# One transformer block for 64 images on one core: the token rows kept in place in h, the first patches on two banks, and part of the splitting moved between engines

## The chip, the core and the metric

The kernel runs on one core of one Trainium2 chip. The metric is the device time of one execution in microseconds. The kernel before takes 345.2 us (median of 3 runs, 344.67 to 348.42). The profiled execution took 343.51 us.

## What is computed

64 images of 3 x 96 x 96 pixels are cut into 36 patches each. A patch of 768 values is projected to 256 features (`L0_tok_W`), bias and position are added, and a class token is put in front, so each image has 37 tokens. On them runs one block:

```python
    h = _L0_tok_ref(x, L0_tok_W, L0_tok_b)
    h = jnp.concatenate([jnp.broadcast_to(cls_tok, (h.shape[0], 1, h.shape[2])), h], axis=1)
    h = h + _L0_attn_ref(_layernorm(h, axis=-1), L0_attn_W_key, L0_attn_W_query, L0_attn_W_value, L0_attn_W_proj)
    h = h + _L0_ffn_ref(_layernorm(h, axis=-1), L0_ffn_weight, L0_ffn_bias)
    return h
```

The attention is causal, with 16 heads of 16 features and a projection behind it. `_L0_ffn_ref` rounds its input and its weight to fp8 with one scale for the whole tensor, so it can start only when the largest value of all images is known.

## The kernel before, in words

Three images (111 token rows) make a group. There are 22 groups, numbered g; the last has one image. The first pass (steps i = -4 to 23) does everything up to the second layernorm, the second pass does the fp8 layer for pairs of groups. All orders are written out by hand: each engine has a function `step(i, q)`, called for every i, and semaphores join the engines. In step i the engines work on groups around i: patches of i+2 and i+3, keys and queries of i+1, softmax of i, weighted values, division and output projection of i-1, second layernorm of i-2. Keys, queries and layernorms are made for two groups at a time, so an even step and the odd step behind it make one round; "a pair" below means such a round.

To keep fp32 accuracy, each operand of a matmul is split in a high part (rounded by ScalarE, `x_high`, `ln_high`, `attn_high`, `probs_high`; or VectorE, `q_high`, `k_high`) and a low part, the difference (`x_low`, `q_low`, `probs_low` on GpSimd; `ln_low`, `attn_low`, `k_low` on VectorE).

What the change touches, for one group:
- `patches` (TensorE, 18 matmuls of 256 columns, L353, those of group 0 in another order at L366) writes bank 2. `tokens` (VectorE, L914) adds the row terms and writes a small tile `tok`; `token_statistics` takes mean and variance and copies `tok` to `h` (L921). Since bank 2 is shared, the patches of an odd group wait until `tokens` of the group before is done.
- `layernorm` (ScalarE, L620) and `turn_layernorms` (TensorE, L332) into bank 0; `copy_layernorms` (ScalarE, L633) and `low_layernorms` (VectorE, L900); then `keys` and `queries` (L395) and `values` (L423).
- `copy_queries` (ScalarE, L641 and L643), `round_queries` (VectorE, L942), `low_queries` (GpSimd, L811), `split_keys` (VectorE, L931 to L936).
- `plain_scores` (L490, L495) into two score tiles, b = 0 and 1; `maxima` (VectorE, L955); `turn_max` (L339); `high_max` and `low_max` (VectorE, L888, L893); `shifted_scores` (L453, L460); `exponentials` (ScalarE, L671, twice for each b); `low_probs` (GpSimd, L826). Plain scores of the next group use the same tiles, so each b of them waits for the exponentials of that b.
- `weighted_values` (L384), `sum_parts` (VectorE, L995), `invert_sums` (L1001), `divide` (VectorE, L1008), `turn_attention` (L431), `copy_attn_t` (ScalarE, L658), `low_attention` (VectorE, L906), `output_projection` (L474), `add_attention` (VectorE, L965, into `tok[SECOND]`, copied to `h` at L973).

`keep_busy` (L503) multiplies zeros where TensorE would wait. SyncE issues all loads from one queue in the order in which they are written.

## Time and profile before

| | us |
|---|---|
| median of 3 runs | 345.2 |
| profiled execution | 343.51 |
| its span | 341.7 |
| TensorE busy | 294.5 (86%) |
| VectorE busy | 263.7 (77%) |
| GpSimd busy | 222.2 (65%) |
| ScalarE busy | 164.8 (48%) |

The span is the time from the first to the last instruction. Busy times of TensorE are an upper bound, since the matmuls overlap and their ends are modelled. The first pass ends near 299 us, the second one fills the rest. In the slices of the page TensorE is at eight or nine tenths from the second slice to the end of the first pass, and its granted clock is full but for a few slices.

### The profile page before, as it was taken

To read this page: it belongs to the slowest core of one execution; us is meant where nothing else is said; L and a number is where in the kernel's file an instruction comes from. 1 tells how busy PE (TensorE), PEld (TensorE's weight loads), DVE (VectorE), ACT (ScalarE), POOL (GpSimd) and SP (SyncE) were. 2 spreads that over 40 slices of the span, in tenths; PEclk is the share of its full clock that TensorE was granted. 3 is DMA by queue.
4 is the path that set the end of the run, shared out by engine and by line. 5 is a ranking of instruction groups with operands and counts; after the bars stand their busy time and mean duration, and the time that the engine had idled before them with its cause. 6 is when DMAs were issued, how large, how long until landed. Compare 5 with 4: busy or idle time off the path is not lost.

```text
span 341.7 us, 8125 instructions
## 1 busy us (share of the span) xinstructions
PE 294.5 (86%) x3060; PEld 238.2 (70%) x3060; DVE 263.7 (77%) x626; ACT 164.8 (48%) x276; POOL 222.2 (65%) x278
## 2 busy tenths in 40 slices
PE   6799988999999999989899899899999999535552
PEld 3677776798798789769688687787887776323331
DVE  2267599698698688697787886986986956679995
ACT  5337761644752763563655556547616633034420
POOL 8364857667858857957867777677577465225561
PEclk9699989989989899999999999999999999955555
DMA  7621030030020030020110200200000000001114
GB/s 243 210 56 37 3 81 3 0 82 2 3 82 2 0 82 3 8 76 2 42 40 2 66 16 3 82 2 3 0 4 2 2 0 2 3 0 51 55 53 124
DMA packets 7887, 13.03 MB, mean 38 GB/s; under 512 B 1309, under 2 KB 4138, under 8 KB 7850
## 3 DMA queue, kind: packets, MB, share of 16 engines
q1 hardware_dynamic: 7850, 12.53, 12.9%
q8 instruction: 24, 0.39, 0.5%
q14 instruction: 13, 0.11, 0.1%
HBM read 10.10 MB, written 2.42 MB: 37 GB/s over the span
## 4 chain that ended last, share of the span: by engine, by line
PE 67%; DVE 12%; issue 7%; POOL 6%; ACT 3%; DMA 3%; SPq 1%; POOLq 0%; DVEq 0%; ACTq 0%
PE bank L353 13%; PE scores L460 10%; PE scores L490 7%; PE scores L453 6%; PE bank L423 6%; PE scores L495 5%; PE bank L474 5%; PE bank L384 4%; PE bank L395 4%; POOL y_fp L865 4%; DMA row_pos_sb<-row_pos 3%; DVE row_max L955 3%; DVE weighted L995 2%; ACT probs_high L671 2%; PE bank L503 2%
## 5 line engine op out<-in xcount | busy, mean ns | idle before, releaser
L826 POOL TENSOR_TENSOR probs_low<-probs,probs_high 111x888 f16<-111x888 f32 (+1 forms) x44 | 80.5, 1841 | 7.8 <-ACT probs_high L671 7.8
L671 ACT ACTIVATE probs<-scores 111x888 f32<-111x888 f32 (+1 forms) x44 | 39.1, 889 | 16.9 <-PE scores L460 16.7
L955 DVE TENSOR_REDUCE row_max<-scores 111x8 f32<-111x888 f32 (+1 forms) x44 | 45.0, 1044 | 0.1
L811 POOL TENSOR_TENSOR q_low<-q_full,q_high 128x444 fp32r<-128x444 f32 x22 | 26.4, 1202 | 28.3 <-DVE q_high L942 28.3
L353 PE MATMUL bank<-w_tok_high,x_high 128*111 128x256 f32 (+1 forms) x126 | 37.4, 297 | 2.2 <-DVE tok L914 2.2
L671 ACT ACTIVATE probs_high<-scores 111x888 f16<-111x888 f32 (+1 forms) x44 | 39.1, 888 | 0.0
L787 POOL TENSOR_TENSOR var_eps<-mean_var,eps_col 111x1 f32<-111x1 f32 (+1 forms) x44 | 8.7, 197 | 46.8 <-DVE mean_var L976 24.5
L804 POOL TENSOR_TENSOR x_low<-x_sb,x_high 128x666 fp32r<-128x666 f32 (+1 forms) x22 | 35.8, 1628 | 1.6 <-ACT x_high L614 1.5
L353 PE MATMUL bank<-w_tok_low,x_high 128*111 128x256 f32 (+1 forms) x126 | 35.8, 285 | 0.0
L353 PE MATMUL bank<-w_tok_high,x_low 128*111 128x256 f32 (+1 forms) x126 | 35.7, 283 | 0.0
L995 DVE TENSOR_REDUCE weighted<-bank 111x68 f32<-111x204 f32 (+1 forms) x88 | 27.4, 362 | 4.3 <-PE bank L384 4.2
L490 PE MATMUL scores<-aux_keys_wide,aux_bf 40*111 40x444 bf16 (+1 forms) x88 | 25.5, 369 | 5.4 <-ACT probs_high L671 5.4
L789 POOL TENSOR_TENSOR rstd<-var_eps,minus_half 111x1 f32<-111x1 f32 (+1 forms) x44 | 26.4, 600 | 3.5
L658 ACT ACTIVATE attn_high<-bank 128x222 fp32r<-128x222 f32 (+1 forms) x22 | 7.8, 353 | 41.6 <-PE bank L431 41.6
L460 PE MATMUL scores<-q_high,k_high 32*111 32x222 f32 (+1 forms) x176 | 27.4, 307 | 0.0
L384 PE MATMUL bank<-v_parts,probs_high 111*128 111x51 bf16 (+1 forms) x352 | 25.5, 190 | 1.1 <-issue 0.5
L948 DVE TENSOR_TENSOR v_rest<-bank,v_parts 111x256 f32<-111x256 f32 (+1 forms) x22 | 9.3, 423 | 21.8 <-ACT v_parts L651 21.3
L865 POOL TENSOR_TENSOR y_fp<-y_sum,y_magic 111x512 bf16<-111x512 f32 x11 | 13.8, 1258 | 18.0 <-DVE y_sum L1161 18.0
L614 ACT ACTIVATE x_high<-x_sb 128x666 fp32r<-128x666 f32 (+1 forms) x22 | 16.1, 733 | 19.4 <-PE bank L353 17.2
L384 PEld LDWEIGHTS bank<-v_parts,probs_high 111*128 111x128 f16 (+1 forms) x352 | 21.2, 99 | 5.9 <-issue 2.9
L384 PE MATMUL bank<-v_parts,probs_low 111*128 111x51 bf16 (+1 forms) x352 | 25.0, 188 | 0.0
L453 PE MATMUL scores<-aux_bf,aux_keys_wide 104*128 104x111 bf16 x352 | 24.8, 213 | 0.0
(143 smaller groups left out, 857.4 us busy)
## 6 DMA issues: line engine op xcount, KB each, us to landing
x_sb<-x_groups SPq DMA_DIRECT2D x22, 333.0 KB, 3.0
out<-h SPq DMA_DIRECT2D x10, 192.0 KB
w_tok_sb<-w_tok SPq DMA_DIRECT2D x2, 384.0 KB, 4.3
out<-h SPq DMA_DIRECT2D x10, 30.0 KB
w_q_sb<-w_q SPq DMA_DIRECT2D x1, 256.0 KB, 4.7
w_k_sb<-w_k SPq DMA_DIRECT2D x1, 256.0 KB, 8.4
w_v_sb<-w_v SPq DMA_DIRECT2D x1, 256.0 KB, 8.8
w_ffn_sb<-w_ffn SPq DMA_DIRECT2D x1, 256.0 KB, 7.2
```

The costliest lines, as they stand in the source:

```text
L353: mm = pe.matmul(bank[2][0:n, 0:DIM], xs[:, c, 0:n], ws[:, c, :], start=(c == 0 and k == 0), stop=(c == CHUNKS - 1 and k == 2))
L384: mm = pe.matmul(bank[out_bank][:, at:at + PARTS * VW], part[b][0:n, s * ROWS:s * ROWS + WIDE], v_parts[p][0:n, head, :, :], start=(part i ...
L453: pe.matmul(scores[b][:, s // 4, (s % 4) * ROWS:(s % 4 + 1) * ROWS], aux_keys_wide[:, at:at + WIDE], aux_bf[:, :], start=(s % 4 == 0), sto ...
L460: mm = pe.matmul(heads_of(b, j, half, n), ks[r:r + 32, half, p, 0:n], qs[r:r + 32, p, half, :, :], start=False, stop=(half == 1 and k == 2 ...
L490: pe.matmul(scores[b][0:n, j, 0:4 * ROWS], aux_bf[MASK_ROW:AUX, 0:n], aux_keys_bf[MASK_ROW:AUX, 0:4, :], start=True, stop=False, skip_grou ...
L671: ins = act.activation(dst[:, :, 0:n].rearrange("p (j s) t -> p j s t", j=2), scores[b][0:n, :, 0:4 * ROWS].rearrange("p j (s t) -> p j s ...
L789: pool.tensor_tensor(rstd[q][0:n, :], var_eps[q][0:n, :], minus_half[0:n, :], ALU.pow).then_inc(ready, 1)
L804: pool.tensor_tensor(x_low[p][:, :, 0:n], x_sb[p][:, :, 0:n], x_high[p][:, :, 0:n].bitcast(F32), ALU.subtract).then_inc(x_low_ready, 1)
L826: pool.tensor_tensor(slots_of(probs_low, b, n), probs[0:n, part, 0:n], slots_of(probs_high, b, n), ALU.subtract).then_inc(probs_low_ready, 1)
L865: pool.tensor_tensor(y_fp8[p][:, :, :].rearrange("p g d -> p (g d)"), y_sum[p][:, :], y_magic[p][:, :], ALU.subtract).then_inc(y_rounded, 1)
L955: dve.tensor_reduce(row_max[0:n, b * 8:(b + 1) * 8].rearrange("p (j s) -> p j s", j=2), scores[b][0:n, :, 0:4 * ROWS].rearrange("p j (s t) ...
L995: ins = dve.tensor_reduce(dst[:, f], src[:, f * 4:(f + 1) * 4], AX_X, ALU.add)
```

## The change

- **h in place.** The tiles `tok` are gone. `tokens` and `add_attention` write the group's slice of `h` itself, statistics and layernorms read it there, and the four copies of each pair (L921, L973) are gone, with the waits on them.
- **Layernorms in bank 1.** `turn_layernorms` writes bank 1 instead of bank 0 and stands behind both parts of `plain_scores` instead of between them. The second half of the weighted values no longer waits for `ln_low`.
- **Queries.** ScalarE now rounds `q_high` (behind the exponentials), and the copies are split: `q_plain` first, then `attn_high`, then the two copies `q_full`. `plain_scores` waits only for `q_plain` and `k_parity`, and `k_parity` is made first of the four steps of `split_keys`.
- **VectorE's order.** `divide` is a scalar_tensor_tensor with a factor 1.0 instead of a tensor_tensor. In odd steps `low_attention` stands ahead of the statistics and the keys; in even steps the first maxima stand ahead of `v_rest`, and `ln_low` behind both maxima.
- **Layernorm and GpSimd.** ScalarE makes the second layernorm of a pair behind the second exponentials, not between the two. GpSimd takes `probs_low` ahead of both `q_low`.
- **The beginning.** The loads of the row terms stand ahead of the second patches, and the key weights ahead of the query weights. Groups 0 and 1 use banks 2 and 1; their low parts are made by VectorE; GpSimd zeroes `probs_low` later. ScalarE and VectorE have their own order for steps -2 and -1. Six and four of the `keep_busy` matmuls are gone, and the spreading of the fp8 weight's maximum stands behind the first plain scores.

```diff
-            sp.dma_start(x_sb[1][:, :, :], x[1]).then_inc(x_loaded[1], 16)
             sp.dma_start(row_add_sb[:, :], row_add).then_inc(row_terms_loaded, 16)
             sp.dma_start(row_pos_sb[:, :], row_pos).then_inc(row_terms_loaded, 16)
+            sp.dma_start(x_sb[1][:, :, :], x[1]).then_inc(x_loaded[1], 16)
...
-                sp.wait_ge(x_low_ready, g - 1)
+                if g < 4:
+                    sp.wait_ge(x_first_low_ready, g - 1)
+                else:
+                    sp.wait_ge(x_low_ready, g - 3)
...
-                wait(pe, attn_low_ready, g - 2)
+                wait(pe, h2_added, g - 2)
...
-                        mm = pe.transpose(bank[0][:, at:at + n], ln[e][0:n, c * 128:(c + 1) * 128], ident_sb[0:n, 0:n])
+                        mm = pe.transpose(bank[1][:, at:at + n], ln[e][0:n, c * 128:(c + 1) * 128], ident_sb[0:n, 0:n])
...
+            def first_patches(g, n):
+
+                high, low = x_high[g], x_low[g]
+                rows_first = [(high, w_tok_high), (low, w_tok_high), (high, w_tok_low)]
+                weights_first = [(high, w_tok_high), (high, w_tok_low), (low, w_tok_high)]
+                products = (rows_first, weights_first)[g]
+                pe.wait_ge(x_high_ready, g + 1)
+                for k, (xs, ws) in enumerate(products):
+                    if xs is low:
+                        pe.wait_ge(x_first_low_ready, g + 1)
                     for c in range(CHUNKS):
-                        if k != 1 and c % (CHUNKS // 2) == 0:
-                            pe.wait_ge(w_high_ready if k == 0 else w_low_ready, 1 + c // (CHUNKS // 2))
-                        mm = pe.matmul(bank[2][0:n, 0:DIM], xs[:, c, 0:n], ws[:, c, :],
+                        if g == 0 and xs is high and c % (CHUNKS // 2) == 0:
+                            pe.wait_ge(w_high_ready if ws is w_tok_high else w_low_ready, 1 + c // (CHUNKS // 2))
+                        mm = pe.matmul(bank[2 - g][0:n, 0:DIM], xs[:, c, 0:n], ws[:, c, :],
...
+                    elif g == 0:
+                        pe.wait_ge(scale_step, 1)
                     else:
-                        pe.wait_ge(ln_low_ready, groups(g + 3))
+                        pe.wait_ge(attn_low_ready, g)
...
-                pe.wait_ge(q_copied, g + 1)
-                pe.wait_ge(k_copied, g + 1)
+                pe.wait_ge(q_plain_ready, g + 1)
+                pe.wait_ge(k_parity_ready, g + 1)
                 for b in range(2):
-                    if b == 1 and p == 1 and runs(g, 1):
-                        turn_layernorms(g + 1)
...
+                if p == 1 and runs(g, 1):
+                    turn_layernorms(g + 1)
...
-                    if isinstance(i, int) and i == 0:
-                        keep_busy(bank[0], AWAIT_PATCHES)
...
-                    spread_amax(0, 128)
                     pe.wait_ge(masks_ready, 2)
-                    keep_busy(scores[1][:, 0, :], AWAIT_QUERIES)
                 if runs(i, 1):
                     plain_scores(i + 1, 1 - p)
+                if isinstance(i, int) and i == -1:
+                    spread_amax(0, 128)
...
+                act.activation(q_plain[:, :, :, :], both_halves(bank[1]), ACT.Copy).then_inc(q_plain_ready, 2)
+
+            def scale_queries(g):
+
                 wait(act, q_low_ready, g)
-                src = bank[1][:, 0:2 * HALVES * ROWS].rearrange("p (c e t) -> p c e t", c=2, e=2)
-                act.activation(q_plain[:, :, :, :], src, ACT.Copy)
...
+            def round_queries(g, pair):
+
+                act.wait_ge(q_copied, groups(g + 2))
+                wait(act, shifted_done, 2 * g - 4)
+                act.activation(q_high[pair][:, :, :, :, :], q_full[:, :, :, :, :], ACT.Copy).then_inc(q_high_ready, 2)
...
-                    if b == 0 and g % 2 == 0:
-                        pair_layernorms(g + 2)
-
-            def pair_layernorms(g):
-                for e in range(2):
-                    if g + e < GROUPS:
-                        layernorm(g + e, e)
...
+                    if g % 2 == 0 and g + 2 + b < GROUPS:
+                        layernorm(g + 2 + b, b)
 
             def step(i, q):
                 p = q % 2
+                if isinstance(i, int) and i == -2:
+                    layernorm(0, 0)
+                    round_weights(q_weights_loaded, w_q_sb, w_q_high, qk_weights_high)
+                    round_weights(v_weights_loaded, w_v_sb, w_v_high, v_weights_high)
+                    layernorm(1, 1)
+                    convert_masks()
+                    copy_layernorms(0)
+                    round_patches(2, 0)
+                    return
...
+                if p == 1 and runs(i, 1):
+                    scale_queries(i + 1)
...
+            pool.wait_ge(w_low_ready, 2)
+            for part in probs_low:
+                pool.memset(part[:, :], 0.0).then_inc(probs_zeroed, 1)
...
+                if runs(i, 0):
+                    low_probs(i)
                 if p == 1 and runs(i, 1):
                     low_queries(i + 1, (q + 1) % 4 // 2, 0)
-                if runs(i, 0):
-                    low_probs(i)
...
-                dve.tensor_tensor(tok[g % 2][0:n, :], bank[2][0:n, 0:DIM], row_add_sb[0:n, :], ALU.add).then_inc(h_added, 1)
+                dve.tensor_tensor(h_of(g), bank[1 if g == 1 else 2][0:n, 0:DIM], row_add_sb[0:n, :], ALU.add).then_inc(h_added, 1)
...
-                dve.bn_stats(stats[k][0:n, :], tok[k][0:n, :]).then_inc(stats_done, 1)
-                dve.tensor_copy(h[0:n, bass.ds(g, 1), :].rearrange("p g d -> p (g d)"), tok[k][0:n, :]).then_inc(h_kept, 1)
+                wait(dve, ln_ready, g - 1)
+                dve.bn_stats(stats[k][0:n, :], h_of(g)).then_inc(stats_done, 1)
...
+            def first_low_patches(g):
+                dve.wait_ge(x_high_ready, g + 1)
+                dve.tensor_tensor(x_low[g][:, :, :], x_sb[g][:, :, :], x_high[g][:, :, :].bitcast(F32),
+                                  ALU.subtract).then_inc(x_first_low_ready, 1)
...
-                dve.tensor_tensor(attn[0:n, :, :], weighted[0:n, :, 0:HEAD],
-                                  inv_sum[0:n, :].rearrange("p (h o) -> p h o", o=1).to_broadcast([n, HEADS, HEAD]),
-                                  ALU.mult).then_inc(attn_ready, 1)
+                dve.scalar_tensor_tensor(out=attn[0:n, :, :], in0=weighted[0:n, :, 0:HEAD], scalar=1.0,
+                                         in1=inv_sum[0:n, :].rearrange("p (h o) -> p h o", o=1).to_broadcast([n, HEADS, HEAD]),
+                                         op0=ALU.mult, op1=ALU.mult).then_inc(attn_ready, 1)
...
+                if isinstance(i, int) and i == -2:
+                    tokens(0)
+                    token_statistics(0)
+                    first_low_patches(1)
+                    low_part(w_k_sb, w_k_high, w_k_low, qk_weights_high, 1, qk_weights_ready)
+                    tokens(1)
+                    token_statistics(1)
+                    return
...
+                    if runs(i, -1):
+                        low_attention(i - 1)
                     if runs(i, -2):
                         second_statistics(i - 2)
                     if runs(i, 1):
                         split_keys(i + 1, (q + 1) % 4 // 2)
-                    if runs(i, -1):
-                        low_attention(i - 1)
-                    if runs(i, 1):
-                        round_queries(i + 1, (q + 1) % 4 // 2)
...
-                    rest_of_values(i + 1, 1 - p)
-                    maxima(i + 1, 0)
+                    if p == 0 or i < 0:
+                        maxima(i + 1, 0)
+                        rest_of_values(i + 1, 1 - p)
+                    else:
+                        rest_of_values(i + 1, 0)
+                        maxima(i + 1, 0)
+                    maxima(i + 1, 1)
                     if p == 0 and runs(i, 2):
                         low_layernorms(i + 2)
-                    maxima(i + 1, 1)
```

VectorE, one odd step of the first pass, from the division to the first maxima of the next group. Before:

```order
L1008 TENSOR_TENSOR attn<-weighted,inv_sum 111x256
L893 TENSOR_TENSOR aux_bf<-scores,aux_bf 16x111
L972 BN_STATS stats<-tok 111x6
L973 COPY h<-tok 111x256
L976 BN_AGGR mean_var<-stats 111x2
L931 CAST k_high<-bank 128x444
L933 TENSOR_SCALAR k_parity<-bank,parity_sb 128x2x2x111 x2
L936 TENSOR_TENSOR k_low<-bank,k_high 128x444
L906 TENSOR_TENSOR attn_low<-bank,attn_high 128x222
L942 CAST q_high<-q_full 128x888
```

Now:

```order
L1032 SCALAR_TENSOR_TENSOR attn<-weighted,inv_sum 111x256
L926 TENSOR_TENSOR aux_bf<-scores,aux_bf 16x111
L939 TENSOR_TENSOR attn_low<-bank,attn_high 128x222
L998 BN_STATS stats<-h 111x6
L1000 BN_AGGR mean_var<-stats 111x2
L968 TENSOR_SCALAR k_parity<-bank,parity_sb 128x2x2x111 x2
L971 CAST k_high<-bank 128x444
L973 TENSOR_TENSOR k_low<-bank,k_high 128x444
```

The copy and the rounding of the queries are gone, the division is another instruction, and `attn_low` stands ahead of all that follows the maxima.

ScalarE, one odd step. Before:

```order
L641 ACTIVATE q_plain<-bank 128x444
L643 ACTIVATE q_full<-bank,parity_sb 128x2x2x111 x2
L658 ACTIVATE attn_high<-bank 128x222
L671 ACTIVATE probs<-scores 111x888
L671 ACTIVATE probs_high<-scores 111x888
L671 ACTIVATE probs<-scores 111x888
L671 ACTIVATE probs_high<-scores 111x888
L651 ACTIVATE v_parts<-bank 111x16x16
L626 ACTIVATE v_parts<-v_rest 111x16x16
```

Now:

```order
L649 ACTIVATE q_plain<-bank 128x444
L676 ACTIVATE attn_high<-bank 128x222
L655 ACTIVATE q_full<-bank,parity_sb 128x2x2x111 x2
L689 ACTIVATE probs<-scores 111x888
L689 ACTIVATE probs_high<-scores 111x888
L689 ACTIVATE probs<-scores 111x888
L689 ACTIVATE probs_high<-scores 111x888
L669 ACTIVATE v_parts<-bank 111x16x16
L663 ACTIVATE q_high<-q_full 128x888
L636 ACTIVATE v_parts<-v_rest 111x16x16
```

`attn_high` has passed the two copies `q_full`, and `q_high` has come in behind the exponentials.

TensorE, from the values of the first group to its plain scores (step -1). Before:

```order
L423 MATMUL bank<-w_v_high,ln_low 111x256 x2
L571 MATMUL bank<-ident_sb,amax_col 128x128
L503 MATMUL scores<-warm 111x444 x6
L490 MATMUL scores<-aux_keys_wide,aux_bf 111x444 x2
L495 MATMUL scores<-k_parity,q_plain 111x222 x4
```

Now:

```order
L437 MATMUL bank<-w_v_high,ln_low 111x256 x2
L502 MATMUL scores<-aux_keys_wide,aux_bf 111x444 x2
L507 MATMUL scores<-k_parity,q_plain 111x222 x4
L502 MATMUL scores<-aux_keys_wide,aux_bf 111x444 x2
L507 MATMUL scores<-k_parity,q_plain 111x222 x4
L584 MATMUL bank<-ident_sb,amax_col 128x128
```

The six matmuls on zeros are gone and the spreading of the maximum has moved behind the scores.

## Rows read from the trace of the kernel before

**Rows 1.** Busy time in stretches: start:end, length, PE, PEld, DVE, ACT, POOL, granted clock

```profile
56.00:272.50 216.50, 204.97 (x2343) 172.39 (x2341) 175.71 (x452) 116.58 (x197) 154.03 (x195) 0.98 0.09 24
80.00:104.20 24.20, 23.80 (x265) 20.41 (x263) 19.38 (x51) 13.05 (x23) 17.84 (x23) 0.93 0.11 30
128.40:152.70 24.30, 22.63 (x265) 18.97 (x263) 20.18 (x51) 13.35 (x23) 17.95 (x23) 1.00 0.12 30
225.50:248.90 23.40, 22.61 (x265) 18.95 (x263) 18.92 (x51) 12.77 (x22) 17.02 (x23) 1.00 0.01 2
```

**Rows 2.** Chain of waits within one pair (177 to 201 us): start, length, work

```profile
176.99 2.31 PE bank L353 x18
187.99 0.81 ACT probs_high L671
193.55 1.24 DVE attn L1008
201.26 0.30 PE bank L353
```

**Rows 3.** Timeline of TensorE, same pair; idle time before it in brackets

```profile
188.84 0.58 PE L490 MATMUL scores<-aux_keys_wide,aux_bf 40*111 40x444 bf16 x2 [0.50 <-ACT probs_high L671]
194.84 0.41 PE L431 MATMUL bank<-ident_sb,attn 111*128 111x111 f32 x2 [1.10 <-DVE attn L1008]
```

**Rows 4.** Timeline of VectorE, same pair

```profile
181.38 0.42 DVE L1008 TENSOR_TENSOR attn<-weighted,inv_sum 111x256 f32<-111x256 f32 x1
189.11 0.42 DVE L948 TENSOR_TENSOR v_rest<-bank,v_parts 111x256 f32<-111x256 f32 x1 [1.73 <-ACT v_parts L651]
193.48 1.30 DVE L1008 TENSOR_TENSOR attn<-weighted,inv_sum 111x256 f32<-111x256 f32 x1
195.45 0.28 DVE L973 COPY h<-tok 111x256 f32<-111x256 f32 x1
198.37 0.61 DVE L942 CAST q_high<-q_full 128x888 fp32r<-128x888 f32 x1
```

**Rows 5.** Timeline of GpSimd, same pair

```profile
188.87 1.88 POOL L826 TENSOR_TENSOR probs_low<-probs,probs_high 111x888 f16<-111x888 f32 x1 [0.48 <-ACT probs_high L671]
192.90 1.59 POOL L804 TENSOR_TENSOR x_low<-x_sb,x_high 128x666 fp32r<-128x666 f32 x1
```

**Rows 6.** Timeline of ScalarE, same pair

```profile
186.59 0.60 ACT L620 ACTIVATE ln<-tok,shift,rstd 111x256 f32<-111x256 f32 x1 [0.35 <-POOL shift L798]
188.95 0.55 ACT L633 ACTIVATE ln_high<-bank 128x444 fp32r<-128x444 f32 x1
189.90 0.74 ACT L614 ACTIVATE x_high<-x_sb 128x666 fp32r<-128x666 f32 x1
194.21 1.15 ACT L643 ACTIVATE q_full<-bank,parity_sb 128x444 f32<-128x444 f32 x2
```

**Rows 7.** Timeline of VectorE in the second pass

```profile
305.03 0.69 DVE L1161 SCALAR_TENSOR_TENSOR y_sum<-y_scaled,y_magic 111x512 f32<-111x512 f32 x1
```

**Rows 8.** Chain of waits, first 30 us

```profile
3.00 9.09 DMA row_pos_sb<-row_pos
13.15 3.22 PE bank L353 x18
20.44 0.61 PE bank L332 x4
26.16 1.12 PE scores L503 x6
27.28 0.51 PE scores L490 x2
```

**Rows 9.** Timelines of ScalarE and TensorE at the start

```profile
7.66 0.76 ACT L614 ACTIVATE x_high<-x_sb 128x666 fp32r<-128x666 f32 x1
9.63 1.44 PE L366 MATMUL bank<-w_tok_low,x_high 128*111 128x256 f32 x6
```

**Rows 10.** Timeline of VectorE, the fp8 weight's rounding in step 1

```profile
53.36 2.26 DVE L1142 TENSOR_TENSOR w_fp<-w_sum,w_magic 128x512 bf16<-128x512 f32 x1
```

122 lines of the change are left out of this document (55 added, 67 removed).

## The prediction

> **What bounds the kernel now.** I read the stretches first, then the chain of waits, then the timelines of one pair.
>
> The stretches [rows 1] show a first pass that repeats: the nine pairs from 56.0 to 272.5 us take 216.5 us, 24.3 us for one at full clock. TensorE is busy 22.6 of these, VectorE 20.2, GpSimd 18.0, ScalarE 13.4. So TensorE bounds a pair but for some 1.7 us, and only what shortens its idle time, or its own work, moves the end. In the pair at 80 us the granted clock averages 0.93: part of it ran at 1.2 GHz instead of 2.4. There TensorE was busy 23.80 instead of 22.63 us, and yet the pair took no longer (24.2). The slower clock filled the holes. Three of the nine pairs are of this kind. In the pair at 225 us, when the patches run out, 23.4 us suffice.
>
> The chain of waits [rows 2] shows where the holes are: it leaves TensorE twice per pair. Once for `probs_high` of ScalarE, where the second plain scores wait 0.50 us. Once for the division on VectorE, where the turning of the attention waits 1.10 us [rows 3].
>
> The timeline of VectorE [rows 4] tells why the division is late. It starts at 193.48 and takes 1.30 us; the same instruction in the even step takes 0.42. On GpSimd `x_low` runs from 192.90 to 194.49 meanwhile [rows 5], and the division ends 0.3 us behind it. So it was held until `x_low` was done.
>
> The beginning has another chain [rows 8]: TensorE waits for the row terms until 13.15, although the first product was computed at 11.07 [rows 9], and the second waits because the two share bank 2. Then follow the layernorm (transposed from 20.44) and six matmuls on zeros (1.12) ahead of the first plain scores at 27.28.
>
> **The pair, edit by edit.** Times are those of the pair that begins at 176.99.
>
> *Even step.* The second layernorm moves behind the second exponentials. ScalarE had it at 186.59 with 0.35 idle before it [rows 6], so the second exponentials start 0.9 us earlier and end at 187.85 instead of 188.79. TensorE is through with the first plain scores at 187.8, so the 0.50 us hole closes. But the transposes now come behind the second plain scores: 188.85 to 189.3, on ScalarE `ln_high` 0.55 [rows 6], keys at about 190.1. They began at 190.16 before. The hole has only moved: gain 0.1 us.
>
> *VectorE from there on.* The first maxima no longer stand behind `v_rest`, which had waited 1.73 us for ScalarE and began at 189.11 [rows 4]. They start at 187.9 and end at 188.9, `v_rest` 189.3, second maxima 190.3, `ln_low` 190.85. The sums then wait for TensorE's second weighted values (191.65), and the division starts at about 192.7 instead of 193.48. Unheld it ends at 193.1. TensorE has finished the queries at 194.84 - 1.10 = 193.74 [rows 3], or 193.67 with the gain above. So the division is no longer late, and the hole of 1.10 closes.
>
> *Is the division held?* The new form, a scalar_tensor_tensor, stands in this trace only in the second pass (0.69 us for 512 columns), where it never overlaps GpSimd [rows 7]. Its price beside GpSimd is therefore bounded by 0.42 (the same columns, free) and 1.30 (held) [rows 4]. I take 0.42. A reason for it: the old form shows 0.42 whenever nothing is in its way, so the new form need only lack the hold. A reason against it is the first rival below.
>
> *Copies and rounding.* Four copies of 0.28 and a rounding of 0.61 leave VectorE [rows 4]. None lies ahead of TensorE's waits now, so they are worth nothing by themselves; they are what lets VectorE afford an idle time (next). ScalarE gets `q_high`: from `x_high`, 0.74 for 666 columns [rows 6], about 1.0 for 888. It stands behind all exponentials, where ScalarE waited 3 us for the queries each pair, and is covered. GpSimd does `probs_low` before `q_low`; both are done before TensorE asks, some 2 us later.
>
> *The new wait.* `attn_low` now stands first behind the maxima on VectorE, and needs `attn_high`, which needs TensorE's transposes and follows `q_plain`. VectorE idles about 1.3 us there. Behind it wait the statistics, the keys, `v_rest` and the maxima. With T for the start of the transposes: `attn_low` ends at T + 1.3, `k_parity` T + 3.0 (TensorE asks at T + 4.6), `k_low` T + 4.1 (T + 6.4), and the maxima end 1.7 us into the next pair, before its first tokens at 2.4. The smallest margin is 0.7 us. No loss.
>
> A pair thus shrinks from 24.27 (176.99 to 201.26) [rows 2] by 1.10 + 0.1 to about 23.05 us. That still has some 0.4 idle. The slower clock now costs nearly its whole price, since few holes are left: 23.80 - 22.63 = 1.17, of which 0.9 shows. I expect it in three of nine pairs, as before, for nothing in the rows tells which. Nine pairs: 9 x 23.05 + 3 x 0.9 = 210.2 against 216.5 [rows 1], **-6.3**.
>
> **The beginning.** The row terms are issued ahead of the second patches, which had landed before 7.66 [rows 9], while the row terms landed at 12.09 [rows 8]. Between these bounds (7.7 and 12.1) I put the second patches at 11.5, near the upper one, since they now take the row terms' place; the row terms at about 10.8. Then: high part 12.3, products on bank 1 without waiting for the tokens of group 0, 12.3 instead of 13.15. With the shorter way through the statistics (no copy), transposes start at 19.3 instead of 20.44: 1.1 us (bounds 0, if the patches land at 12.1 at the slow clock, and 2.1). The six matmuls on zeros and the spread go: 1.5. `k_parity` and `q_plain` are ready when the values are. The four matmuls on zeros before the patches of group 3 hid the wait for the tokens; 0.2. The shifted scores of group 0 start 2.8 us earlier. Of these, 0.6 is lost again because GpSimd still has the low part of the projection weights to do, ahead of the statistics of groups 2 and 3. **-2.2**.
>
> **The first round** (31 to 56 us) has the same held division: **-1.2**. In step 1 VectorE also rounds the fp8 weight, four instructions of which the last takes 2.26, stretched by GpSimd [rows 10]; TensorE waits about 1.3 us behind them. They start 3.55 us after the transposes instead of 3.33, since VectorE idles for `attn_low`: the stall stays, **+0.2**. **The last steps** lose two copies and the wait for `probs_low`, and are paced by matmuls on zeros: between 0 and -1, **-0.5**. The second pass does not change.
>
> The sum is -6.3 - 2.2 - 1.2 + 0.2 - 0.5 = -10.0 us: 333.5 against the profiled execution's 343.51. The median before stands 1.7 above that execution; carried over, **335**.
>
> **Rivals.**
>
> *The division is still held.* Two operands in SBUF are read as before, and only the operation differs. Then it starts at 192.7, while GpSimd, 0.5 us earlier than before (its second `probs_low` no longer waits 0.48 [rows 5]), has `x_low` until 194.0; the division ends at 194.3 and the hole shrinks from 1.1 to 0.6. Seven pairs at 23.75, two without patches at 23.05, and 0.4 for each of three slow-clock stretches make 213.5, -3.0; with -0.5 instead of -1.2 in the first round the sum is -6.0, **339**. For it speaks that in the only rows where this form runs GpSimd is idle; nothing shows it free. The Trainium skill, "SBUF — State Buffer", section "Who interferes with whom", says that a VectorE instruction with two SBUF inputs contends with a GpSimd instruction that reads SBUF, whatever the operation; by that rule this rival is the outcome. The trace agrees with it for the old form.
>
> *The clock falls in every pair.* TensorE's plain and shifted scores use few rows of the array, and three pairs fell with no hole just before. If all nine do: six more times 1.17, 7.0 us, **342**. Against it: less idle time than before, and the pairs at full clock had more.
>
> *Slower: VectorE behind `attn_high`.* If ScalarE gets `attn_high` out later than T + 0.9, everything behind `attn_low` slides. It decides once that is over 0.7 us late: tokens, then the odd patches, then a hole on TensorE in each pair. At 2 us late it costs 1.3 x 11 = 14, less the 10 gained: **349**. Only a ScalarE still busy with the step before could do it, and it waited 3 us for the queries.
>
> *Better.* No slow clock in the nine pairs and the second patches landing early: 2.7 + 1.5 less, **331**.
>
> That the change does not do what it says in the pair is excluded by the order of the instructions; at the beginning it is the case of the second patches at 12.1 us, worth 1 us.
>
> **Chances.** Forecast 0.45, held division 0.30, better 0.12, clock 0.08, slower 0.05. The range 330 to 341 holds the first three, less their tails. A measurement of this kernel tells about 1% (3.5 us) from no change: faster by more, 0.88, within it 0.08, slower 0.04.
>
> **What would show it.** Division in odd steps 0.42 beside a running `x_low` (or over 1); no wait of the transposes for it; pairs of about 23.05; keys waiting for `ln_high` by 0.3 to 0.4 us; first transposes near 19.3; plain scores near 24.5 with no wait on them; the fp8 stall still there; VectorE idle 1.3 us before `attn_low`. It would be wrong if pairs stay near 24, or the new idle time passes on to the maxima.

## The result and the profile after

The changed kernel takes 343.8 us (median of 18 runs, 338.1 to 346.7), the kernel before beside it 345.8 (18 runs, 343.4 to 351.2). The ratio of the two is 0.988, 95% interval 0.984 to 0.991. The ratio compares the undisturbed runs of both alone, the medians all of them, so the first gives a gain of about 4 us and the second of 2. Either is small beside the 10 that were forecast: 335 us is missed, and the range of 330 to 341 too. The profiled execution took 340.66 us (span 338.9), against 343.51 before.

Stretches of the changed kernel; start:end, length, busy time of PE, PEld, DVE, ACT and POOL with the number of instructions, then the granted clock:

```profile
118.50:141.90 23.40, 22.54 (x264) 18.85 (x263) 20.08 (x45) 13.86 (x23) 17.71 (x23) 1.00 0.11 31
54.50:79.00 24.50, 22.39 (x239) 18.80 (x239) 18.98 (x45) 13.01 (x23) 13.85 (x20) 0.86 0.11 29
230.80:254.50 23.70, 23.51 (x262) 20.13 (x262) 18.63 (x45) 12.27 (x23) 16.35 (x23) 0.93 0.01 2
254.50:270.00 15.50, 15.29 (x139) 12.64 (x137) 10.39 (x23) 8.23 (x15) 6.91 (x7) 0.78 0.00 1
```

A pair at full clock takes 23.44 us from division to division instead of 24.27 [rows 2]: it gained 0.83, not 1.22. TensorE still has 0.9 us of holes in it. The other three rows show stretches where the clock fell; two of them lie after 230 us, where the kernel before had full clock (1.00 in the last of [rows 1]; its last stretch at the lower clock ends at 120.7 us).

Timelines of one pair: TensorE, VectorE (three rows), GpSimd; start, length, line, in brackets the idle time before:

```profile
190.73 0.41 PE L445 MATMUL bank<-ident_sb,attn 111*128 111x111 f32 x2 [0.68 <-DVE attn L1032]
189.10 1.57 DVE L1032 SCALAR_TENSOR_TENSOR attn<-weighted,inv_sum 111x256 f32<-111x256 f32 x1
191.57 0.39 DVE L939 TENSOR_TENSOR attn_low<-bank,attn_high 128x222 fp32r<-128x222 f32 x1 [0.59 <-ACT attn_high L676]
194.87 1.41 DVE L1006 TENSOR_SCALAR normed<-h,mean_var,rstd 111x256 f32<-111x256 f32 x1
188.77 1.62 POOL L837 TENSOR_TENSOR x_low<-x_sb,x_high 128x666 fp32r<-128x666 f32 x1
```

The division is still held, and longer than before (1.57 us against the 1.30 of [rows 4]), because it now starts 0.3 us behind the start of `x_low` and has to wait for nearly all of it. TensorE waits 0.68 us for it instead of 1.10 [rows 3]. So 0.42 of the 0.83 us come from this hole. The other 0.41 go with the hole ahead of the second plain scores, 0.50 us before [rows 3] and now gone. The third row of VectorE shows another held instruction: `normed` takes 1.41 us beside `probs_low`, and 0.41 in even steps.

The fp8 rounding in step 1, on VectorE, and what TensorE waits for behind it:

```profile
47.30 2.11 DVE L1125 TENSOR_SCALAR w_magic<-w_t 128x512 int32<-128x512 int32 x1
49.44 2.00 DVE L1128 TENSOR_SCALAR w_magic<-w_magic 128x512 f32<-128x512 f32 x1
51.48 1.50 DVE L1174 TENSOR_TENSOR w_sum<-w_t,w_magic 128x512 f32<-128x512 f32 x1
53.01 1.49 DVE L1176 TENSOR_TENSOR w_fp<-w_sum,w_magic 128x512 bf16<-128x512 f32 x1
55.32 0.18 PE L398 MATMUL bank<-v_parts,probs_high 111*128 111x51 bf16 x1 [3.22 <-DVE v_rest L979]
```

The same place in the kernel before, VectorE and GpSimd. GpSimd had been idle for 3.83 us when the first instruction of the rounding started; the other three take 1.25, 2.25 and 2.26 us:

```profile
49.34 0.42 DVE L1093 TENSOR_SCALAR w_magic<-w_t 128x512 int32<-128x512 int32 x1
49.51 1.25 POOL L811 TENSOR_TENSOR q_low<-q_full,q_high 128x444 fp32r<-128x444 f32 x1 [3.83 <-DVE q_high L942]
```

The starts of the 22 divisions are milestones that stand in both traces. They tell where the time went, in us:

| from the division of group to | before | after | difference |
|---|---|---|---|
| start to 0 | 44.65 | 42.48 | -2.17 |
| 0 to 2 (the fp8 rounding) | 28.15 | 29.86 | +1.71 |
| 2 to 14 (six pairs) | 144.95 | 140.21 | -4.74 |
| 14 to 20 (three pairs) | 68.51 | 71.19 | +2.68 |
| 20 to 21 | 7.12 | 7.11 | 0.0 |

So the beginning is as forecast in size, six pairs gave 0.8 each, and over 4 us were given back at two places. Of the 1.71 us, 1.05 lie between the divisions of groups 0 and 1, where the rounding stands, and 0.66 between 1 and 2, where the clock fell.

### The profile page after: what moved, and what is told of

The parts are those of the page before. It is cut to its first block and busy times, and to the rows that moved or that the text cites. A ratio compares the mean times of both kernels' runs of the same rounds, so it can differ in the third digit from the quotient of the medians.

```text
span 338.9 us, 7962 instructions
## 1 busy us (share of the span) xinstructions
PE 294.4 (87%) x3050; PEld 238.4 (70%) x3050; DVE 266.1 (79%) x573; ACT 173.0 (51%) x287; POOL 216.2 (64%) x276
## 5 line engine op out<-in xcount | busy, mean ns | idle before, releaser
L361 PE MATMUL bank<-w_tok_high,x_high 128*111 128x256 f32 (+1 forms) x120 | 36.1, 301 | 0.6 <-DVE h L946 0.5
L361 PE MATMUL bank<-w_tok_low,x_high 128*111 128x256 f32 (+1 forms) x120 | 34.6, 288 | 0.0
L361 PE MATMUL bank<-w_tok_high,x_low 128*111 128x256 f32 (+1 forms) x120 | 34.4, 286 | 0.0
L837 POOL TENSOR_TENSOR x_low<-x_sb,x_high 128x666 fp32r<-128x666 f32 (+1 forms) x20 | 31.4, 1574 | 2.8 <-ACT x_high L624 2.8
L398 PE MATMUL bank<-v_parts,probs_high 111*128 111x51 bf16 (+1 forms) x352 | 24.2, 189 | 4.1 <-DVE v_rest L979 3.5
L822 POOL TENSOR_TENSOR rstd<-var_eps,minus_half 111x1 f32<-111x1 f32 (+1 forms) x44 | 25.4, 577 | 3.5
L844 POOL TENSOR_TENSOR q_low<-q_full,q_high 128x444 fp32r<-128x444 f32 x22 | 25.2, 1168 | 2.3 <-ACT q_high L663 2.3
L649 ACT ACTIVATE q_plain<-bank 128x444 fp32r<-128x444 f32 x11 | 5.9, 541 | 36.6 <-issue 34.4
L398 PE MATMUL bank<-v_parts,probs_low 111*128 111x51 bf16 (+1 forms) x352 | 23.8, 187 | 0.0
```

The source lines that it names most:

```text
L361: mm = pe.matmul(bank[2][0:n, 0:DIM], xs[:, c, 0:n], ws[:, c, :], start=(c == 0 and k == 0), stop=(c == CHUNKS - 1 and k == 2))
L398: mm = pe.matmul(bank[out_bank][:, at:at + PARTS * VW], part[b][0:n, s * ROWS:s * ROWS + WIDE], v_parts[p][0:n, head, :, :], start=(part i ...
L822: pool.tensor_tensor(rstd[q][0:n, :], var_eps[q][0:n, :], minus_half[0:n, :], ALU.pow).then_inc(ready, 1)
L837: pool.tensor_tensor(x_low[p][:, :, 0:n], x_sb[p][:, :, 0:n], x_high[p][:, :, 0:n].bitcast(F32), ALU.subtract).then_inc(x_low_ready, 1)
```

## The experiments

Times are medians, ratios are to the kernel before on the same chip. Where a pair's length is given, it is that of pairs in which the granted clock is full, read from division to division; most of these lengths repeat within 0.03 us, which the medians do not (the clock falls at other places in each execution). Each run has one profiled execution, so what is said of its clock and its waits is read from one execution.

### Is the division held, and by what?

`e1_free_division`: x_low of the odd step waits for the division.

```diff
     wait(pool, tok_done, g - 1)
+    if p == 1:
+        wait(pool, attn_ready, g - 4)
     pool.tensor_tensor(x_low[p][:, :, 0:n], ...
```

> The changed kernel, with one wait more: in odd steps GpSimd starts x_low only when the division of VectorE is done (before, it started 0.33 us ahead of it and the division took 1.57 us). Held division as the cause: the division takes 0.42 us in odd steps too, TensorE's wait of 0.68 us for it goes, a pair at full clock takes about 22.8 us instead of 23.44, and ten pairs bring 5 to 7 us: 337 to 339 us against 343.8. Rival, the clock: TensorE loses its idle time but the granted clock falls more often and gives it back: division 0.42, pairs at full clock 22.8, and a total within 2 us of the changed kernel. Rival, the hold only moves: attn_low or the statistics are stretched by the later x_low and the pair stays at 23.4.

Measured: 337.2 us, ratio 0.973 (0.967 to 0.980). The timeline has VectorE's division and `attn_low` and GpSimd's `x_low`:

```profile
142.68 0.41 DVE L1034 SCALAR_TENSOR_TENSOR attn<-weighted,inv_sum 111x256 f32<-111x256 f32 x1
144.53 0.39 DVE L941 TENSOR_TENSOR attn_low<-bank,attn_high 128x222 fp32r<-128x222 f32 x1 [1.14 <-ACT attn_high L676]
143.26 1.60 POOL L839 TENSOR_TENSOR x_low<-x_sb,x_high 128x666 fp32r<-128x666 f32 x1 [0.83 <-DVE attn L1034]
```

And a pair of this kernel, in the view of the stretches:

```profile
131.56:154.11 22.55, 22.36 (x264) 18.91 (x264) 18.75 (x46) 13.76 (x23) 17.79 (x22) 1.00 0.12 33
```

The pair is 0.89 us shorter than in the changed kernel, more than expected; the hold did not move to another instruction. The total is 3.3 us under that of `e2` (next), the same order on the same chip, where ten such pairs would give 8.9 and 5 to 7 were expected. The clock fell in six places of this profile, in two of them for twice as long; what that costs stands in the section on the prediction.

`e2_old_form`: the changed kernel with the division as a tensor_tensor.

```diff
-    dve.scalar_tensor_tensor(out=attn..., scalar=1.0, ..., op0=ALU.mult, op1=ALU.mult)
+    dve.tensor_tensor(attn[0:n, :, :], weighted[0:n, :, 0:HEAD], inv_sum..., ALU.mult)
```

> The changed kernel, with the division again as a tensor_tensor. If two operands in SBUF are what GpSimd holds, whatever the operation: division again about 1.57 us in odd steps and 0.42 in even ones, pair 23.4, time within 1 us of the changed kernel. If the form does anything: a division longer or shorter by over 0.2 us in odd steps and 2 us or more in the total.

Measured: 340.5 us, ratio 0.984 (0.977 to 0.990); in the pairs at full clock the division takes 1.57 and 0.42 us by turns, as in the changed kernel. GpSimd's `x_low` and the division in an odd step:

```profile
148.28 1.63 POOL L837 TENSOR_TENSOR x_low<-x_sb,x_high 128x666 fp32r<-128x666 f32 x1
148.61 1.57 DVE L1032 TENSOR_TENSOR attn<-weighted,inv_sum 111x256 f32<-111x256 f32 x1
```

The form changes nothing. This run also gives the changed kernel's order on the chip on which `e1`, `e3` and `e4` ran.

So `x_low` on GpSimd holds the division, and the pair without the hold takes 22.55 us, of which TensorE is busy 22.36. The new wait for `attn_high` (1.14 us here) costs nothing, as `f4` shows below.

The order of the two starts decides. The trace of `e3` (below) has the division held in some odd steps and free in two others, with no edit between them. Free, then held:

```profile
114.34 0.44 DVE L1032 SCALAR_TENSOR_TENSOR attn<-weighted,inv_sum 111x256 f32<-111x256 f32 x1
114.44 1.80 POOL L837 TENSOR_TENSOR x_low<-x_sb,x_high 128x666 fp32r<-128x666 f32 x1
159.18 1.62 POOL L837 TENSOR_TENSOR x_low<-x_sb,x_high 128x666 fp32r<-128x666 f32 x1
159.49 1.58 DVE L1032 SCALAR_TENSOR_TENSOR attn<-weighted,inv_sum 111x256 f32<-111x256 f32 x1
```

Started 0.10 us ahead of `x_low`, the division takes 0.44 us and `x_low` 0.18 more than elsewhere. Started 0.31 us behind it, it takes 1.58.

`f1_before_free`: the same wait in the kernel before.

> The kernel before, with one wait more: in odd steps GpSimd starts x_low only when the division is done. If the hold alone made the hole of 1.10 us: the division takes 0.42 us, the hole shrinks to about 0.2, a pair at full clock takes about 23.4 us instead of 24.27, and the total is 5 to 8 us lower, 338 to 341. Rival, it is the late start of the division, which only the change's order moves: the pair stays above 24 us and the total within 2 us.

Measured: 345.6 us, ratio 1.001 (0.996 to 1.005), though the division takes 0.42 us. The pair and the total are those of the rival, but by a way that it did not name. Timelines of VectorE (three rows) and TensorE:

```profile
168.53 0.42 DVE L1010 TENSOR_TENSOR attn<-weighted,inv_sum 111x256 f32<-111x256 f32 x1
169.61 1.26 DVE L975 COPY h<-tok 111x256 f32<-111x256 f32 x1
173.09 0.37 DVE L908 TENSOR_TENSOR attn_low<-bank,attn_high 128x222 fp32r<-128x222 f32 x1
169.00 0.41 PE L431 MATMUL bank<-ident_sb,attn 111*128 111x111 f32 x2 [0.21 <-DVE attn L1010]
173.52 0.49 PE L474 MATMUL bank<-w_proj_high,attn_high 128*111 128x256 f32 x2 [0.66 <-DVE attn_low L908]
188.13 0.58 PE L490 MATMUL scores<-aux_keys_wide,aux_bf 40*111 40x444 bf16 x2 [0.50 <-ACT probs_high L671]
```

A pair, in the view of the stretches:

```profile
144.27:168.53 24.26, 22.78 (x265) 18.92 (x263) 19.80 (x52) 13.15 (x22) 18.01 (x22) 1.00 0.11 31
```

The delayed `x_low` now meets the copy of `tok` to `h`, which takes 1.26 us instead of 0.28, and `attn_low` stands behind the copy and the keys. The hole of 1.10 us before the transposes became holes of 0.21 and 0.66 us. The statistics, which also stand beside `x_low` now, take 0.43 us and are not held. So the pair of before is bounded at 24.25 us by more than the division, and the hold alone is worth nothing there.

### What of the change makes the pair shorter?

`f4_low_attention_late`: both edits (free division, and the rounding spread, below), `attn_low` behind the keys again in odd steps.

```diff
-    if runs(i, -1): low_attention(i - 1)
     if runs(i, -2): second_statistics(i - 2)
     if runs(i, 1):  split_keys(i + 1, ...)
+    if runs(i, -1): low_attention(i - 1)
```

> The changed kernel with both edits, and in odd steps attn_low behind the keys again (k_parity, k_high, k_low), as before the change. VectorE then does not wait 0.6 us for attn_high. If that wait costs nothing, as forecast: a pair at full clock 22.55 us or more (more where TensorE now waits for attn_low, up to 0.3 us per pair, 3 us in all), total 330 to 334. If the wait costs: a pair below 22.55 us and a total of 328 or less.

Measured: 330.5 us, ratio 0.954 (0.949 to 0.959); pair 22.55 us. The place of `attn_low` is worth nothing there.

`h4_low_late_alone`: the same edit in the changed kernel as it is, with the division held.

> The changed kernel with one edit: attn_low behind the keys in odd steps, the division held as it is. The held division delays the keys; attn_low ends 3.5 us behind the start of the transposes, about when TensorE asks. If the new place of attn_low is needed for nothing: pair 23.4, total that of the changed kernel (ratio 0.984 to 0.988). If it covers the hold: TensorE waits 0.2 to 0.7 us for attn_low, pair 23.6 to 24.1, total 2 to 7 us higher.

Measured: four runs between 332.3 and 343.7 us, so the total says nothing here. A pair takes 23.5 us, 0.1 more than in the changed kernel, and TensorE waits for `attn_low` in one pair alone, 0.20 us: the first theory holds for the pair.

`h5_copy_back`: `f4` with one copy, `dve.tensor_copy(spare[0:n, :], h_of(g))`, behind the statistics in `second_statistics`.

> The changed kernel with both edits, attn_low behind the keys, and one copy of 256 columns from SBUF to SBUF (of h, into a tile that nothing reads) behind the statistics of the second layernorm, where the kernel before had it. If a copy beside x_low is held like the division: it takes 1.2 to 1.3 us in odd steps instead of 0.28, attn_low is late and TensorE waits 0.3 to 0.7 us for it, pair about 23.2, total 3 to 6 us above 330.5. Then the copies that left were worth something, against the forecast. If it is not held: 0.28 us, pair 22.55 to 22.7.

Measured: 334.6 us, ratio 0.967 (0.962 to 0.973). VectorE, then TensorE:

```profile
163.88 1.26 DVE L1003 COPY spare<-h 111x256 f32<-111x256 f32 x1
167.55 0.38 DVE L943 TENSOR_TENSOR attn_low<-bank,attn_high 128x222 fp32r<-128x222 f32 x1
167.99 0.49 PE L490 MATMUL bank<-w_proj_high,attn_high 128*111 128x256 f32 x2 [0.65 <-DVE attn_low L943]
```

The copy is held and the pair takes 23.4 us, 0.8 more (one pair takes 23.75, with a wait of 1.02 us for `attn_low`). So with `attn_low` behind it, one of the copies that the change took away costs nearly as much as the held division does.

`h2_layernorms_together`: both edits, but both layernorms ahead of the second exponentials, and their transposes between the two plain scores, as before.

```diff
-    if g % 2 == 0 and g + 2 + b < GROUPS: layernorm(g + 2 + b, b)
+    if b == 0 and g % 2 == 0: (both layernorms)
...
     for b in range(2):
+        if b == 1 and p == 1 and runs(g, 1): turn_layernorms(g + 1)
```

> The changed kernel with both edits, but both layernorms ahead of the second exponentials again and their transposes between the two halves of the plain scores. The second exponentials end 0.6 to 0.9 us later. If the even step's edit is worth something: TensorE waits 0.3 to 0.5 us for probs_high in each pair, pair 22.85 to 23.1, total 3 to 5 us higher than 330.6. If it is worth the 0.1 us that was forecast: pair 22.65 at most.

Measured: 337.1 us, ratio 0.973 (0.965 to 0.980), against 0.955 without the edit. TensorE waits for `probs_high` ten times, 6.4 us in all:

```profile
136.71 0.58 PE L504 MATMUL scores<-aux_keys_wide,aux_bf 40*111 40x444 bf16 x2 [0.89 <-ACT probs_high L689]
```

The one pair at full clock from end to end (129.01 to 152.08 us) takes 23.07 us, 0.5 more than in `e4`. So the even step's edit, both parts of it together, is worth 0.5 us per pair, and about 6 us in all. The clock fell in eight stretches of its profile, against three in that of `e4`. I put what ten pairs at 0.5 leave of the 6 us down to that; it is not shown.

`f8_rest_ahead`: both edits, `v_rest` ahead of the first maxima in even steps. In this kernel `v_rest` of odd groups also reads the other buffer of `v_parts`, so it does not compute the block; the number and size of its instructions are the same, and only its times are used.

> The changed kernel with both edits, and v_rest ahead of the first maxima again in even steps, as before the change. v_rest waits for ScalarE's rounding of the values behind the exponentials (1.7 us in the kernel before), so the maxima end later by 0.4 to 1.3 us. If the order of the maxima is what the division's earlier start comes from: TensorE waits again 0.4 to 1 us in each pair (for the division or for the maxima), pair 23 to 23.5 us, total 4 to 8 us higher. If not: pair 22.55 us, total unchanged.

Measured: 330.8 us, ratio 0.953 (0.947 to 0.959), pair 22.7 us, with a wait of 0.3 us for `ln_high` in each. So the order of the maxima is worth 0.15 us in a pair.

`h1_before_low_ahead`: the kernel before with both edits, and `attn_low` ahead of the statistics and the keys.

> The kernel before with both edits (free division, fp8 rounding spread) and attn_low ahead of the second statistics and the keys in odd steps. There TensorE waits 0.66 us for attn_low (behind a copy that GpSimd holds for 1.26 us), 0.50 for probs_high and 0.21 for the division, pair 24.25. If the late attn_low is the bound: that wait goes, pair about 23.6, total 4 to 6 us under that of both edits alone (0.9841), about 335 to 337. If the pair is bound elsewhere: within 0.2 us of 24.25, the wait grows at another place.

Measured: 357.4 us, ratio 1.033 (1.028 to 1.039), the slowest of all, and far from both theories. It is 16 us more than `f3` (below), from which it differs by the place of `attn_low` alone. VectorE:

```profile
150.51 0.39 DVE L908 TENSOR_TENSOR attn_low<-bank,attn_high 128x222 fp32r<-128x222 f32 x1 [1.44 <-ACT attn_high L658]
228.91 0.39 DVE L908 TENSOR_TENSOR attn_low<-bank,attn_high 128x222 fp32r<-128x222 f32 x1 [2.32 <-ACT attn_high L658]
```

In the old order ScalarE makes both `q_full` ahead of `attn_high` (1.15 us), and VectorE waits for it with keys, `q_high` and maxima behind: 1.44 us in six odd steps, 2.1 to 3.2 in four others. TensorE then stands idle ahead of the plain scores and the weighted values, up to 1.1 us at a time. The pair at full clock from 148.35 us takes 24.82 us, 0.6 more than in `f3`, so ten such pairs make 6 of the 16 us. Behind the first 20 us the clock fell in eight stretches of this profile, two of them twice as long, and the pairs with a fall take up to 28.3 us; that this is the rest is likely, but not shown apart. Thus the slower rival is real in this program. Two things differ in the changed kernel: ScalarE has `attn_high` ahead of `q_full`, and `q_high` left VectorE. Which of them keeps the loss out was not tried.

### The fp8 rounding

`e3_spread_rounding`: the four instructions of the rounding in steps 2, 4, 6 and 8.

```diff
-inside = {0: scale_weights, 1: quantize_weights}
+inside = {0: scale_weights, 2: quantize_exponent, 4: quantize_magic, 6: quantize_sum, 8: quantize_round}
```

> The changed kernel, with the four instructions of the fp8 weight's rounding moved from step 1 to steps 2, 4, 6 and 8, where VectorE has 0.9 us idle ahead of the same place. Stall on the path: TensorE's wait of 3.2 us in step 1 goes, the step from the division of step 0 to that of step 1 falls from 16.4 to about 13.5 us, and the total falls by 2 to 3 us. Rival: step 1 is then bounded by something else that was hidden under the stall (tokens, GpSimd's low parts), and the total falls by under 1 us.

Measured: 331.9 us, ratio 0.957 (0.951 to 0.964), 8.5 us under `e2`: three times what was expected. From division 0 to 1 it takes 11.56 us instead of 16.44 in the changed kernel, and from 1 to 2 11.13 instead of 13.42. The first part, 4.9 us, is the stall itself, more than was expected. The second part goes with the clock: in the changed kernel, `e1` and `e2` it falls right behind the stall (from 55.9, 56.4 and 60.0 us on), in `e3` and `e4` it does not fall there. (`h4`, where the stall stands too, does not show the fall and takes 11.11 us from 1 to 2, so it does not follow every time.) The instructions themselves shrink, as in the next kernel, where both edits are made.

`e4_free_and_spread`: both edits.

> Both edits together: x_low behind the division in odd steps, and the fp8 rounding in steps 2, 4, 6 and 8. If the two are independent and both on the path, 7 to 10 us below the changed kernel, 334 to 337 us. If the clock gives the idle time back, within 3 us of the changed kernel with a mean granted clock lower by 0.02 or more.

Measured: 330.6 us, ratio 0.955 (0.950 to 0.961). The rounding in the timeline of VectorE; of 7.1 us in step 1, 2.2 are left:

```profile
56.73 0.42 DVE L1127 TENSOR_SCALAR w_magic<-w_t 128x512 int32<-128x512 int32 x1
79.30 0.42 DVE L1130 TENSOR_SCALAR w_magic<-w_magic 128x512 f32<-128x512 f32 x1
101.85 0.68 DVE L1180 TENSOR_TENSOR w_sum<-w_t,w_magic 128x512 f32<-128x512 f32 x1
125.97 0.68 DVE L1184 TENSOR_TENSOR w_fp<-w_sum,w_magic 128x512 bf16<-128x512 f32 x1
```

A pair, in the view of the stretches:

```profile
158.31:180.87 22.56, 22.36 (x264) 18.92 (x263) 18.74 (x47) 13.76 (x23) 17.84 (x22) 1.00 0.12 32
```

This version beats both kernels, by 4.5% and by about 3%. Its total is not separated from that of `e3`, though its pair is 0.88 us shorter than the pairs of `e3` in which the division is held. Part of the reason stands in the trace of `e3`: two of its pairs, those with the free divisions shown above, take 22.6 us without the edit. The rest stays open; the intervals overlap, and the clock fell at other places in the two profiles.

`f2_before_spread`: the kernel before with the rounding spread.

> The kernel before, with the fp8 weight's rounding in steps 2, 4, 6 and 8. If the stall was on the path before too: the step between the divisions 0 and 1 falls from 15.4 to about 12 us, total 3 to 4 us lower, about 342. If the changed order made the stall what it is (TensorE waits 3.2 us there in the changed kernel, about 1.3 before): total lower by 1.3 us at most.

Measured: 343.9 us, ratio 0.995 (0.991 to 0.999). The step from division 0 to 1 falls from 15.39 to 11.41 us, so the stall was on the path before too; but the next takes 13.69 instead of 12.76, with a lower clock, and the total moves by 1.7 us only.

`f3_before_both`: the kernel before with both edits.

> The kernel before with both edits. Its distance to the changed kernel with both edits (ratio 0.9554) is what the change itself brings when the division is not held and no stall stands in step 1. If the forecast's other terms are right (the other holes of a pair, the beginning): 336 to 338 us, so that the change brings 5 to 7 us. If the change lives from the division alone: under 333 us, so that it brings 2 us or less.

Measured: 341.3 us, ratio 0.984 (0.979 to 0.989). Against `e4` that is 3% more: with the division free and the stall gone, the change itself is worth about 10 us, not 4, and more than the 5 to 7 that were expected. That this is also the forecast for the change as it stands is chance: the forecast got there by a free division, these two kernels by two further edits.

### The beginning and the clock

`f5_patches_ahead`: both edits, the second patches ahead of the row terms in the queue.

> The changed kernel with both edits, and the second patches ahead of the row terms in the queue again, as before the change. If the order of the queue is the gain of the beginning: the row terms land at about 12.1 us instead of 10.3, the first transposes start at 19.7 to 20 instead of 17.9, total 1.8 us higher, about 332.5. If the two banks alone make it (TensorE does the second patches meanwhile): the transposes within 0.5 us of 17.9, total unchanged.

Measured: 329.1 us, ratio 0.953 (0.948 to 0.957), no slower. ScalarE has the second `x_high` at 8.03 us instead of 11.1 to 12.4 and VectorE the row terms at 12.15 instead of 10.2 to 11.6. The first transposes start at 19.21, between the two theories; in the other kernels of the changed order they start between 17.90 and 20.84, in those of the old order between 19.72 and 20.95. The gain of the queue's order is smaller than that scatter.

`f6_zeros_back`: both edits, `keep_busy` six and four times again.

> The changed kernel with both edits, and the six matmuls on zeros ahead of the first plain scores and the four in step 0 again. If they only take time: 1.1 us for the six and up to 0.75 for the four, total 1 to 2 us higher, about 332. If they hold the clock: the slower clock at 38 to 45 us, which three of the six profiles of the changed order show, stays away, and the total is the same or lower by up to 1.5 us.

Measured: 330.4 us, ratio 0.958 (0.952 to 0.964). From the first transposes to the first plain scores 6.61 us instead of 5.57: the six cost 1.0. The total does not tell it from `e4`.

`f7_zeros_before_keys`: both edits, two matmuls on zeros ahead of the keys of each pair.

> The changed kernel with both edits, and two matmuls on zeros (888 columns, 0.37 us at full clock) ahead of the keys of each pair, where the stretches at the slower clock begin. If more work there holds the clock: no stretch at 1.2 GHz in the pairs, which cost 1.6 us each where no hole hides them (two or three in a run, 3 to 5 us), against 10 times 0.37, so a total within 1.5 us and a mean granted clock higher by 0.01. If not: total 3.7 us higher, about 334.5, with as many stretches.

Measured: 330.1 us, ratio 0.955 (0.951 to 0.959); pair 22.87 us, 0.3 more, and still three stretches at the lower clock, two of them in the pairs. So the zeros do not keep it up; the price of ten pairs is within the interval.

## Why the prediction was wrong, step by step

**The division is held.** This is the step that failed first: I took 0.42 us, between bounds of 0.42 and 1.30. It was 1.57, outside them, because the hold lasts until `x_low` is done, and a division that starts earlier behind the start of `x_low` is held longer. So the hole of 1.10 did not close; 0.68 us of it are left. The rival at 0.30 had the mechanism and the hole (0.6), but not the sum: its 339 us is a median and was 343.8, and the -6.0 under it were -2.85 in the profiled execution. Its pair, 23.75, was too long, as the even step gained more. The Trainium skill, "SBUF — State Buffer", section "Who interferes with whom", says that a VectorE instruction with two inputs in SBUF contends with GpSimd's reads, and that copies, casts and tensor_scalar can too, in their two-port modes. By that rule the rival is the outcome. The first is shown here by `e2`, the second fits the copies (1.26 us instead of 0.28) and the fp8 rounding (2.11 instead of 0.42); in which mode they ran, no run tells. The reason that I gave for 0.42, that the old form shows it when nothing is in its way, says nothing of the new form beside GpSimd.

**"The hole of 1.10 closes" took a wait for a bound.** `f1` took the hold away and closed most of that hole, and the pair stayed. Other work was late by the same amount. With the division free, the change shortens a pair by 1.70 us (24.25 to 22.55). The forecast let the hole for `probs_high` only move, to a wait of 0.3 to 0.4 us of the keys for `ln_high`. In the pairs of the changed kernel that wait is not there (0.27 us stand in the first round). Each part undone alone: the even step's edit, forecast at 0.1, 0.5 (`h2`); a copy beside `x_low`, forecast at nothing, 0.8 (`h5`). The order of the maxima, on which my start of the division at 192.7 rested, is worth 0.15 (`f8`, where the keys wait 0.27 us for `ln_high`). Of 1.7 that is 1.45; that parts undone one by one add up is not given, so I do not claim to have the rest.

**The new wait** was forecast at 1.3 us and free. It is 0.59, and free (`f4`, `h4`). The slower rival named its only way, a late ScalarE, and `h1` shows it in the old order: 1.44 us of waiting and more, 11 us slower than before, a good part of it with the clock down.

**The fp8 rounding**, +0.2 in the sum, was mis-sized. It took 7.1 us instead of 6.2 and step 0 to 1 grew by 1.05. Of that, 0.9 is the longer rounding. Before, GpSimd was idle when its first instruction started (0.42 us); now `probs_low` comes ahead of `q_low` and is there first (2.11). I had moved `probs_low` on GpSimd and costed it at nothing without asking what VectorE does meanwhile.

**The beginning**, -2.2: the milestone shows -2.17, by luck. The first transposes start 2.3 us earlier (18.11 instead of 20.44), where 1.1 was forecast; from there to the plain scores it is 1.2 less, of which 1.0 is the zeros (`f6`); and from there to the first division 1.4 more (18.80 instead of 17.44), with the clock down at 38.5 us. In `e4`, whose clock does not fall there, that last piece takes 17.45. The scatter is as large as the term: the first division starts between 40.9 and 45.0 us in the 13 profiles of the changed order, between 43.9 and 45.7 in the five of the old one. The queue's order is not shown to matter (`f5`).

**The clock**, three stretches of 0.9 us as before, was mis-sized in price and place. The profile has stretches at 38.5, 55.9 (twice as long), 233.4 and 257.5 us (twice as long). From division 14 to 20 the kernel lost 2.7 us against the kernel before; the forecast had a gain of three pairs there. From division 15 to 20 it takes 58.90 us, and 54.38 in `e2`, the same order with no fall there: 4.5 us. With the 2.3 between divisions 1 and 2 and the 1.4 at the beginning that is about 8 us for the clock, where 2.7 stood in the sum, so in this execution the clock is the largest of the wrong terms (an estimate, since it rests on one execution of each). The held division comes next, at 0.4 us in each of seven pairs. The price of a fall depends on the holes left: next to nothing in the kernel before (24.2 to 24.3 us for a pair with or without it), 0.7 us with the held division (24.13 in `e2` instead of 23.44), 1.6 without it (24.12 in `e4` instead of 22.55). Where the clock falls just ahead of an odd division in `e2`, the division takes 0.40 us: it comes too late to be held, and the fall costs less. Part of every gain on holes is thus taken back. The last steps, -0.5, are inside this.

## What to carry to other kernels

A hold by GpSimd is not bound to one instruction: what matters here is which VectorE instructions with all their inputs in SBUF start behind the start of GpSimd's long ones, and moving either moves the hold. Put the GpSimd work behind the instruction that TensorE waits for, and beside it VectorE work of a kind that was not held in these traces: `attn_low`, with one input in PSUM, took 0.39 us beside `x_low` in `e1`, and the statistics 0.43 in `f1`. And a wait in a timeline is worth its length only when nothing behind it is late by as much; one run with the wait removed in the old kernel settles that.

## What was not expected of the hardware

Stretches at the lower of the two clocks (1.2 instead of 2.4 GHz by the lengths of the same matmuls) come in the tightest pairs too. The timeline of TensorE in `e4`, at the start of a double stretch and elsewhere:

```profile
130.10 0.77 PE L409 MATMUL bank<-ln_high,w_k_high 128*128 128x222 f32 x2
130.67 0.63 PE L409 MATMUL bank<-ln_high,w_k_low 128*128 128x222 f32 x2
38.64 0.39 PE L409 MATMUL bank<-ln_high,w_k_low 128*128 128x222 f32 x2
```

The view of the stretches, with the granted clock in the third place from the end; the second row lies inside the double stretch:

```profile
130.00:150.00 20.00, 19.97 (x209) 17.99 (x206) 15.30 (x39) 9.01 (x17) 12.91 (x16) 0.83 0.13 37
131.00:136.00 5.00, 5.00 (x38) 4.90 (x37) 2.19 (x8) 0.01 (x1) 2.97 (x3) 0.50 0.23 68
```

The third row of the timeline is the same work at full clock. In the pairs of these two kernels the stretches begin within 0.3 us of where the keys begin, and where one has come the next pair often has one too, 24.1 us later (105.95 and 130.1 here, 233.4 and 257.5 in the changed kernel). TensorE had no hole just ahead. What sets it off stays open.
